# 128-head attention: another step order on TensorE and VectorE, and the scaling of P on ScalarE

**Profile.** How to read it: one execution, slowest core, us unless ns; L and a number is a source line. 1 busy time by engine, 2 the same in 40 slices (tenths; PEclk the granted TensorE clock), 3 DMA queues, 4 the chain that set the end, 5 groups by cost and what they waited for, 6 DMA issues and landing times.

```text
span 1122.4 us, 15565 instructions
## 1 busy us (share of the span) xinstructions
PE 970.6 (86%) x5415; PEld 710.9 (63%) x5416; DVE 643.9 (57%) x1378; ACT 399.6 (36%) x850; POOL 292.2 (26%) x352
## 2 busy tenths in 40 slices
PE   7067987999991899868999999999999879999995
PEld 4023444666661345456888888888888668888884
DVE  5264764422224345677777777787776756444445
ACT  3003453221220432224555555455555432222222
POOL 1000000200005055432443433334341305343420
PEclk9657999799996899888999999999999999999998
DMA  9992009401113200001112111121101105434321
GB/s 258 124 151 79 3 7 383 160 19 38 42 37 115 75 1 1 29 1 38 39 39 76 39 39 38 41 74 39 38 11 38 57 11 151 124 99 131 100 71 37
DMA packets 44473, 80.05 MB, mean 71 GB/s; under 512 B 5280, under 2 KB 30096, under 8 KB 44400
## 3 DMA queue, kind: packets, MB, share of 16 engines
q1 hardware_dynamic: 40544, 73.03, 23.5%
q0 software_dynamic: 1264, 4.06, 1.0%
q10 hardware_dynamic: 2592, 2.00, 0.8%
HBM read 69.74 MB, written 9.34 MB: 70 GB/s over the span
## 4 chain that ended last, share of the span: by engine, by line
PE 75%; DVE 12%; DMA 5%; ACT 4%; issue 2%; SPq 1%; POOL 0%; DVEq 0%; ACTq 0%; POOLq 0%
PE PS L1485 11%; PE PS L1078 9%; PE PS L408 7%; PE PS L1497 6%; PE PS L1091 5%; PE PS L1069 5%; PE PS L1130 4%; PE PS L425 4%; PE PS L1114 3%; PE PS L700 2%; PE PS L1100 2%; DVE QK_low L1324 2%; DMA A<-qk_parts 2%; PE PS L1810 2%; ACT QK_high L1230 2%
## 5 line engine op out<-in xcount | busy, mean ns | idle before, releaser
L1554 POOL CAST WP_high<-A 128x256 fp32r<-128x256 f32 x128 | 53.1, 415 | 241.7 <-DVE rinv L1338 235.4
L1556 POOL TENSOR_TENSOR WP_low<-A,WP_high 128x256 fp32r<-128x256 f32 x128 | 99.1, 774 | 10.3
L1979 DVE TENSOR_REDUCE negmax<-PS 128x1 f32<-128x128 f32 (+3 forms) x128 | 59.0, 485 | 59.1 <-PE PS L1780 59.0
L1238 ACT ACTIVATE A<-PS,negmax 128x128 f32<-128x128 f32 (+3 forms) x128 | 67.2, 525 | 46.9 <-DVE negmax L1332 44.3
L1445 ACT ACTIVATE A<-PS 128x512 f32<-128x512 f32 x50 | 29.8, 598 | 143.9 <-PE PS L1485 143.9
L1627 DVE TENSOR_TENSOR A<-PS,A 128x512 f32<-128x512 f32 x44 | 30.4, 691 | 85.0 <-PE PS L1485 80.5
L1485 PE MATMUL PS<-XT_high,W_high 128*128 128x512 f32 x200 | 78.5, 393 | 0.5 <-DVE XT_low L1185 0.5
L1485 PE MATMUL PS<-XT_low,W_high 128*128 128x512 f32 x200 | 78.4, 392 | 0.0
L1485 PE MATMUL PS<-XT_high,W_low 128*128 128x512 f32 x200 | 78.3, 392 | 0.0
L1324 DVE SCALAR_TENSOR_TENSOR QK_low<-PS,QK_high 128x512 fp32r<-128x512 f32 x64 | 44.2, 691 | 59.2 <-ACT QK_high L1230 59.1
L1341 DVE TENSOR_SCALAR A<-A,rinv 128x128 f32<-128x128 f32 (+3 forms) x128 | 74.9, 585 | 4.5
(11 more groups left out here) (279 smaller groups left out, 2607.3 us busy)
## 6 DMA issues: line engine op xcount, KB each, us to landing
A<-in_w_qkv SPq DMA_DIRECT2D x16, 768.0 KB, 4.4
A<-in_w_chunks SPq DMA_DIRECT2D x25, 384.0 KB, 3.4
A<-in_L_w_gate_up SPq DMA_DIRECT2D x8, 1024.0 KB, 13.3
A<-qk_parts SPq DMA_DIRECT2D x24, 256.0 KB, 14.3
A<-in_L_w_down SPq DMA_DIRECT2D x8, 512.0 KB, 12.2
A<-in_w_o SPq DMA_DIRECT2D x16, 256.0 KB, 2.6
A<-cw_rows SPq DMA_DIRECT2D x8, 512.0 KB, 3.9
qk_parts<-A SPq DMA_DIRECT2D x8, 384.0 KB, 10.9
```

What stands on the lines that cost most here:

```text
L1238: nc.scalar.activation(PB1[:, N % 4, 0:w], PS[:, N % 2, 0:w], ACT.Exp, bias=negmax[:, N % 8:N % 8 + 1], accum_out=rowsum[:, N % 8:N % 8 + ...
L1556: nc.gpsimd.tensor_tensor(WP[m % 2][1][:, half], raw, WP[m % 2][0][:, half].bitcast(F32), ALU.subtract)\
```

**Starting point.**

| what | value |
|---|---|
| time, median of 3 runs | 1129.33 us (1126.91 to 1129.65) |
| profiled execution | 1124.25 us, its span 1122.4 us |
| the head loop | about 512 to 884 us |
| TensorE, VectorE, ScalarE busy, of the span | 970.6, 643.9, 399.6 us |
| high half of q or k, ScalarE, L1230 | 598 ns |
| low half of q or k, VectorE, L1324 | 691 ns |
| maximum, VectorE, L1332, width 512 and 384 | 675 and 542 ns |
| high half of P, ScalarE, L1245, width 384 and 512 | 491 and 587 ns |
| q piece, TensorE, L1078 x6, in the chain | 1.44 us |
| k piece, TensorE, L1078 x6, in the chain | 1.46 us |
| output projection, TensorE, L1130 x12, in the chain | 1.48 us |
| scores of width 384 and 512, L1091 and L1093, in the chain | 0.59 and 0.77 us |

**Reference program.**

```python
# B, S, D, H, HD = 2, 512, 256, 16, 128
h = rmsnorm(x, ln1_w)
q, k, v = h @ wq, h @ wk, h @ wv                 # by head: b s H HD
scores = einsum('bqhd,bkhd->bhqk', q, k) / sqrt(HD)
scores = where(causal, scores, -1e9)
attn = softmax(scores, axis=-1)
ao = einsum('bhqk,bkhd->bqhd', attn, v).reshape(b, s, H * HD) @ wo
x = x + ao
```

**Patch.** In steps i = 0 and 1, TensorE does the projection of q and k ahead of the scores. VectorE's low halves stand in the step of their piece: that of k ahead of the maximum, those of q and v behind it; before, each stood first in the next step. The scaling of P by the reciprocal of its row sum moves from VectorE to ScalarE, behind the high half of P of the tile before.

```diff
@@ TensorE
                 turn(N)
+                if i < 2 and n + 1 < HEADS:
+                    piece("qk"[i], n + 1)
                 if i == 2 and n + 2 < HEADS:
                     piece("v", n + 2)
                 if N + 2 < QT * HEADS:
                     scores(N + 2)
-                if i < 2 and n + 1 < HEADS:
-                    piece("qk"[i], n + 1)
                 if i < 2 and n > 0:
                     values(n - 1, i)
@@ ScalarE
+            def normalise(N):
+                act.wait_ge(sem("d_rinv"), N + 1)
+                w = (N % QT + 1) * P
+                nc.scalar.activation(PB1[:, N % 4, 0:w], PB1[:, N % 4, 0:w], ACT.Copy, scale=rinv[:, N % 8:N % 8 + 1])\
+                    .then_inc(sem("d_norm"), 1)
...
             exps(0)
+            normalise(0)
             for N in range(QT * HEADS):
                 n, i = N // QT, N % QT
                 if N + 1 < QT * HEADS:
                     exps(N + 1)
                 pt_high(N)
+                if N + 1 < QT * HEADS:
+                    normalise(N + 1)
                 if i == 2 and n > 0:
                     aot_high(n - 1)
@@ VectorE
             def reciprocal(N):
                 dve.wait_ge(sem("d_exp"), N + 1)
-                w = (N % QT + 1) * P
+                wait(dve, sem("d_norm"), N - 7)
                 nc.vector.reciprocal(rinv[:, N % 8:N % 8 + 1], rowsum[:, N % 8:N % 8 + 1])\
                     .then_inc(sem("d_rinv"), 1)
-                dve.wait_ge(sem("d_rinv"), N + 1)
-                nc.vector.tensor_scalar(PB1[:, N % 4, 0:w], PB1[:, N % 4, 0:w], rinv[:, N % 8:N % 8 + 1], None,
-                                        ALU.mult).then_inc(sem("d_norm"), 1)
...
-            last = None
             for N in range(QT * HEADS):
                 n, i = N // QT, N % QT
-                if last:
-                    piece_low(*last)
-                last = None
                 if N + 1 < QT * HEADS:
                     reciprocal(N + 1)
                 pt_low(N)
                 if i == 2 and n > 0:
                     aot_low(n - 1)
+                if i == 1 and n + 1 < HEADS:
+                    piece_low("k", n + 1)
                 if N + 2 < QT * HEADS:
                     maxes(N + 2)
-                if i < 2 and n + 1 < HEADS:
-                    last = ("qk"[i], n + 1)
+                if i == 0 and n + 1 < HEADS:
+                    piece_low("q", n + 1)
                 if i == 2 and n + 2 < HEADS:
-                    last = ("v", n + 2)
+                    piece_low("v", n + 2)
```

**Estimate beforehand.** The prediction took the head loop as bound by TensorE at 11.60 us a head. The new serial loop summed to 11.7, adding 3 to 6 us over 32 heads; it predicted 1134 us, range 1120 to 1145.

**Outcome.** The kernel now needs 0.67% more time.

The changed kernel takes 1134.27 us (median of 8 runs, 1131.83 to 1135.97), the kernel before 1126.45 us in the same comparison: ratio 1.0067, 95% interval 1.0052 to 1.0081, slower by 7.8 us. The profiled execution of the kernel after took 1132.27 us.

What follows compares the result with a forecast made beforehand.

Steps and rivals of the forecast that it cites:

- the wait would move rather than go: Head loop: the wait at the projection of v is replaced by longer waits elsewhere; slightly slower, chance of slower 0.48.
- The freed wait: TensorE's projection of v waits for the low half of k, 0.42 us a head; removing it is worth 13 us at most.
- The new chain: Serial chain from k's high half through both halves of AO, 5.02 us; TensorE would reach the output projection at about 4.8.
- The rest of the round: Output projection 1.48, transpose 0.11, q 1.44, scores 0.59, maximum 0.54, low half of q 0.69, k 1.46; hand-offs some 0.4 us.
- The step that was mis-sized: Scaling of P on ScalarE, estimated 0.6 us against 0.679 on VectorE; 0.2 a head if costlier than a plain copy.
- The step that blamed too much: Fourth query tile's maximum behind k's low half, and scaling on ScalarE, in one serial chain: 5.02 us, 11.7 a head.
- The sum: Whole loop: 11.33 us plus some 0.4 of hand-offs makes 11.7, 0.1 to 0.2 a head more; 3 to 6 us over 32 heads.

**Why the prediction was right, and where it was not.**

**Direction and main cause.** The change was forecast slightly slower, because the wait would move rather than go, and it is: 1134.27 against 1126.45 us. The main cause is ScalarE's scaling of query tile 3, which in the new order stands directly ahead of the high half of AO (the product of P and V) on a chain from the k projection to the output projection. "A head" below is the usual time between the starts of the low half of AO of two neighbouring heads, in one profiled execution. A head takes 11.72 us with the whole change. With that one tile of four scaled on VectorE it takes 11.53 us, the kernel before 11.60, and the time is the same as before (1126.32 against 1124.59 us, interval of the ratio 0.9988 to 1.0023); with only that tile on ScalarE, 11.72 again and 1132.47 us (ratio 1.0069).

**The freed wait.** Said: the wait of v for the low half of k goes, worth 13 us at most. It went from 13.4 to 0.3 us. What became of it: with the scaling left on VectorE the new orders gave 0.08 us a head, and 1124.27 us (ratio 0.9984); with both halves of AO moved ahead of the exponential they gave 0.22 us a head and 1124.49 us, though all scaling was on ScalarE. So in the ordinary heads a gain existed, if below the 0.42 us a head that the wait had cost, and the scaling on the chain took 0.20 us a head, 5.6 us over the 28 ordinary heads. Over the whole loop the new orders alone gained nothing: 352.0 us from the first start to the last against 352.1, as the head with the row statistics and the last two took longer.

**The new chain.** Said: high half of k, low half, maximum, exponential, high half of P, scaling, high and low half of AO, 5.02 us, ready for the output projection at a time when TensorE would have reached it at 4.8. From the start of the high half of k to the start of the output projection it took 4.99 us. The match is closer than the working: the eight instructions last 5.15 us in this trace, and they overlap by more than their hand-offs cost. TensorE's load of weights for that projection now waits for AO's low half 31 times, 8.9 us in all, where it waited twice before.

**The rest of the round.** Said: behind the start of the output projection 6.31 us and some 0.4 of hand-offs, through the scores, the maximum, the low half of q and then k. It took 6.73 us, but not along that path. In the ordinary heads TensorE never waited for the low half of q: its loads for q and k waited twice in the whole loop, 2.3 us. TensorE's own list filled the time; in one head of the kernel after the low half of q ended at 646.52 us, and the k projection started at 646.59, directly behind the transposes. The length was right partly by luck.

**The step that was mis-sized.** The scaling was put at 0.6 us on ScalarE, like a plain copy; it took 0.72 at width 512, where a copy of AO of the same width took 0.59. I had left room for this (0.2 a head instead of 0.1). The Trainium skill, "ScalarE: Activation LUTs", section "What ACT_TABLE_LOAD costs", gives an ACTIVATE with immediate scale and bias as 186 ns + 0.833 ns an element, and 93 ns more for each pointer operand; by that a width of 512 takes an estimated 0.71 us with the reciprocal as a pointer and 0.61 as a plain copy. The trace of the kernel after agrees, with 0.72 and 0.59.

**The step that blamed too much.** The forecast blamed two things, the maximum behind the low half of k and the scaling, as one chain of fixed length. They are two conditions, and both are needed: to undo either shortens a head below the kernel before (11.56 us and a time of 1128.57 with the maximum ahead of the low half of k, 11.52 us and 1124.27 with the scaling back on VectorE), and the scaling alone, in the old orders, costs nothing (11.60 us, 1127.16 us). Only the two together lengthen a head. With both kept and the halves of AO moved ahead of them the loss is gone as well (11.38 us).

**The sum.** Said: 0.1 to 0.2 us a head, 3 to 6 us in all. Ordinary heads gave 0.13 us, 3.6 us in all. The total grew by 7.8 us, so more than half of it was in no term of the sum, and the predicted 1134 us lies so close to the measured time partly because the base fell from 1129.33 to 1126.45 us with more runs. Two of the missing terms are seen in the traces:

- 1.1 us in the one head where VectorE takes the row statistics of the first batch between two steps. In the new order TensorE reaches k sooner, and the low half of q is late. In the kernel after ScalarE's scaling waited 1.46 us there, behind it stood the high half of q, and TensorE waited 0.77 us:

```profile
737.41 1.39 DVE L1193 BATCH_NORM_STATS2 bn<-R 128x6 f32<-128x256 f32 x4
...
739.73 0.51 ACT L1250 ACTIVATE A<-A,rinv 128x256 f32<-128x256 f32 x1 [1.46 <-DVE rinv L1347]
...
740.14 0.58 ACT L1230 ACTIVATE QK_high<-PS 128x512 fp32r<-128x512 f32 x1
...
740.75 0.69 DVE L1333 SCALAR_TENSOR_TENSOR QK_low<-PS,QK_high 128x512 fp32r<-128x512 f32 x1 [0.41 <-ACT QK_high L1230]
...
741.50 0.50 PE L1078 MATMUL PS<-XTD_high,WP_high 128*128 128x512 f32 x1 [0.77 <-DVE QK_low L1333]
```

  That head took 12.90 us with the orders alone and 11.60 with the scaling alone, so this part belongs to the orders.
- 1.1 us in the last two heads. There the last low half of AO stands on VectorE directly behind four multiplications of the row norm of the first batch (L1207). These took 3.82 us in the kernel before and 5.16 in the kernel after. VectorE in the kernel before, and then in the one after:

```profile
882.91 3.82 DVE L1207 SCALAR_TENSOR_TENSOR A<-R,rms,biasrow 128x256 f32<-128x256 f32 x4
886.66 0.68 DVE L1351 TENSOR_TENSOR AOT_low<-PS,AOT_high 128x512 fp32r<-128x512 f32 x1
```

```profile
888.04 5.16 DVE L1207 SCALAR_TENSOR_TENSOR A<-R,rms,biasrow 128x256 f32<-128x256 f32 x4
893.12 0.68 DVE L1357 TENSOR_TENSOR AOT_low<-PS,AOT_high 128x512 fp32r<-128x512 f32 x1
```

  All six other kernels show 5.03 to 5.40 us for the four. In the kernel after TensorE's granted clock also falls to its lower level (1.2 of 2.4 GHz) in this stretch, behind a wait of 1.74 us for the last scaling, but that doesn't set the length: with the scaling alone moved to ScalarE TensorE waited the same 1.74 us, the clock stayed at its full level, and the two heads took the same 16.75 us. The last two heads of the kernel after, and then of the one with the scaling alone (the third number from the end of a row is the granted clock):

```profile
876.37:893.12 16.75, 14.14 (x78) 12.15 (x76) 11.54 (x20) 9.11 (x22) 8.17 (x7) 0.80 0.16 48
```

```profile
870.50:887.25 16.75, 11.98 (x78) 9.55 (x76) 11.53 (x20) 9.12 (x22) 8.38 (x7) 1.00 0.16 48
```

  With the orders alone they took 17.35 us, in a kernel that is faster as a whole.

What stays open is why the four multiplications take longer, and 2.4 us outside the loop. The first low half of AO started at 533.0 to 538.6 us in the eight kernels, whose program ahead of it is all but the same, so one execution of each can't place them.

**What to carry to other kernels.**

Where several engines work through their lists in order, follow one whole round of the loop, from the instruction that waits back to itself, and ask of every operation that changes its engine what stands behind it there. Work moved to an idle engine is free only where its list has room: three of four scalings were free on ScalarE, and the fourth cost 0.20 us of 0.72 because it ran ahead of an operation it had run beside. The largest wait in the profile isn't always the one that costs: TensorE's transposes waited 13.5 us for the scaling in the kernel after, with 11.72 us a head, and 14.1 us in the same kernel with both halves of AO moved early, with 11.38. Nor does a low clock always cost: the last two heads took 16.75 us at a mean granted clock of 0.80 in the kernel after, and 16.75 us at 1.00 with nothing but the scaling moved.

**What the runs showed of the hardware that was not expected.**

The scaling on VectorE has two speeds. In the kernel before, the same instruction takes 0.51, 0.57, 0.64 and 0.71 us at widths 128 to 512 in the loop, and 0.29, 0.35, 0.42 and 0.49 us in the 13 of 128 where no work of GpSimd runs or starts with it: 0.22 us less at each width. Here are the slow and the fast form at width 512, of the kernel before:

```profile
730.70 0.71 DVE L1341 TENSOR_SCALAR A<-A,rinv 128x512 f32<-128x512 f32 x1
...
879.06 0.49 DVE L1341 TENSOR_SCALAR A<-A,rinv 128x512 f32<-128x512 f32 x1
```

GpSimd's split of weights is released by the reciprocal, so its cast starts with the scaling: in the kernel with the orders alone, which keeps the scaling on VectorE, the cast started at 640.55 and the scaling at 640.52 us. In that kernel a head falls from 11.52 to 11.30 us at the three last ordinary heads, where GpSimd has no work for 19 us, and with tile 3 alone on VectorE too; the kernel after stays at 11.72 there, its scaling being on ScalarE. The Trainium skill, "SBUF — State Buffer", section "SBUF: two separate sides", says that VectorE and GpSimd share a pair of ports that one of them holds for a whole instruction, for some forms on VectorE. The two speeds agree with that in part: the scaling grows by 0.22 us at every width, though it starts 0.03 us ahead of the cast, which takes 0.40 us with or without it. The four multiplications of the row norm show it more strongly: single ones took 0.47 to 2.06 us in the kernel before, 3.82 us for the four of the first batch while GpSimd was at its split of the next weights, and 1.68 us for those of the second, when GpSimd had nothing to do. No run here moved GpSimd's work away from VectorE's, so the cause is not shown.
